# Moving the bf16 casts of a three-part node table from VectorE to ScalarE, in an order staggered by groups

**Profiler page.** How to read it: one execution, slowest core, us unless ns; L and a number is a source line. 1 busy time by engine, 2 the same in 40 slices (tenths; PEclk the granted TensorE clock), 3 DMA queues, 4 the chain that set the end, 5 groups by cost and what they waited for, 6 DMA issues and landing times. The chain is left out here.

```text
span 3709.1 us, 115891 instructions
## 1 busy us (share of the span) xinstructions
PE 3260.0 (88%) x47655; PEld 2835.7 (76%) x47655; DVE 2412.8 (65%) x4263; ACT 1382.6 (37%) x1592; POOL 707.7 (19%) x494
## 2 busy tenths in 40 slices
PE   4766999599859989969989979979988997997997
PEld 3665888599859979968878858867876885886886
DVE  5876995356356554447747757767776775776776
ACT  1003221233233333335534335535543543553553
POOL 0224775175036417300000000000000000000000
PEclk9886998599769999979979959969987996996998
DMA  2223662276048846527826616625643661662564
GB/s 59 110 25 89 167 167 79 61 201 193 31 130 260 265 147 188 183 76 287 295 106 223 203 49 222 211 92 183 222 156 117 217 221 59 211 221 75 203 211 151
DMA packets 239366, 590.15 MB, mean 159 GB/s; under 512 B 56532, under 2 KB 88464, under 8 KB 239140
## 3 DMA queue, kind: packets, MB, share of 16 engines
q1 hardware_dynamic: 199156, 512.82, 41.6%
q10 hardware_dynamic: 20688, 60.92, 4.6%
q0 software_dynamic: 19392, 14.56, 3.7%
HBM read 516.10 MB, written 75.83 MB: 160 GB/s over the span
## 5 line engine op out<-in xcount | busy, mean ns | idle before, releaser
L823 ACT CAST dsthot<-hot 128x1064 f32<-128x1064 bf16 (+1 forms) x484 | 650.4, 1344 | 715.6 <-PE ps L2076 399.0
L832 PEld LDWEIGHTS ps<-parts,codes 125*128 125x128 bf16 x13200 | 546.2, 99 | 194.3 <-issue 171.0
L846 PE MATMUL ps<-dsthot,msg 128*64 128x152 f32 (+1 forms) x6600 | 678.6, 299 | 9.4 <-ACT dsthot L823 6.0
L832 PE MATMUL ps<-parts,codes 125*128 125x64 bf16 (+1 forms) x13200 | 607.1, 204 | 16.1 <-SPq L982 16.1
L846 PEld LDWEIGHTS ps<-dsthot,msg 128*64 128x64 f32 (+1 forms) x6600 | 574.9, 155 | 34.9 <-ACT dsthot L823 12.1
L911 POOL DMA_INDIRECT attr_slots<-attr_in,addr x425 | 548.3, 1290 | 168.5 <-issue 128.3
L1031 DVE TENSOR_TENSOR msg<-ps,pay_on 128x896 f32<-128x896 f32 (+1 forms) x352 | 348.8, 991 | 288.8 <-PE ps L832 272.8
L832 PE MATMUL ps<-parts,hot 125*128 125x64 bf16 (+1 forms) x11550 | 418.5, 198 | 55.2 <-DVE hot L802 37.7
L832 PEld LDWEIGHTS ps<-parts,hot 125*128 125x128 bf16 x11550 | 400.8, 99 | 79.7 <-DVE hot L802 39.0
L2076 PE MATMUL ps<-dsthot,msg 128*64 128x152 f32 x5500 | 417.3, 297 | 2.2 <-DVE msg L2139 2.2
L2052 PEld LDWEIGHTS ps<-acc,parts 64*128 64x128 f32 x5500 | 344.1, 191 | 67.0 <-issue 67.0
(11 more groups left out here) (302 smaller groups left out, 3495.5 us busy)
## 6 DMA issues: line engine op xcount, KB each, us to landing
hot<-dst_hots SPq DMA_DIRECT2D x178, 494.0 KB, 5.0
hot<-dst_hots SPq DMA_DIRECT2D x178, 456.0 KB, 5.9
codes<-src_hots SPq DMA_DIRECT2D x178, 416.0 KB, 3.2
codes<-src_hots SPq DMA_DIRECT2D x178, 384.0 KB, 3.5
parts<-attr_turned SPq DMA_DIRECT2D x112, 448.0 KB, 3.6
codes<-rel_rows SPq DMA_DIRECT2D x44, 800.0 KB
pay<-pay_dram SPq DMA_DIRECT2D x244, 87.5 KB, 4.2
codes<-src_rows SPq DMA_DIRECT2D x22, 800.0 KB
```

Of the source, the lines that this page charges most:

```text
L823: return nc.scalar.copy(dsthot[:, s, 0:b1 - b0, :], dst16[q][:, b0 * WIN:b1 * WIN].rearrange("p (n w) -> p n w", w=WIN))
L832: m = nc.tensor.matmul(where(b - b0), hot_tile(r, b), table[:, b, k, r * width:(r + 1) * width], start=(r == 0 and k == 0), stop=(r == mas ...
L846: m = nc.tensor.matmul(o, lhs(b - b0), dsthot[:, s, b - b0, :], start=begin, stop=end)
```

**Timings so far.**

| | before |
|---|---|
| time, median of 3 | 3716.08 us (3715.99 to 3717.63) |
| profiled execution, its own time | 3710.97 us |
| span of the profile | 3709.1 us |
| busy: TensorE, VectorE, ScalarE, GpSimd | 88%, 65%, 37%, 19% |
| node stage, 3400.0 to 3422.9 us (22.9 us): TensorE, VectorE, ScalarE busy | 17.75, 15.05, 3.80 us |
| TensorE clock granted in that stretch | 0.50 |

**Reference program.**

```python
for l in range(W1.shape[0]):              # 5 layers
    h = _leaky(x @ W1[l] + b1[l]) @ W2[l] + b2[l]
    e = _leaky(edge_attr @ We1[l] + be1[l]) @ We2[l] + be2[l]
    msg = h[src] * e * dot_scale[l]
    agg = jax.ops.segment_sum(msg, dst, num_segments=n)
    out = x + agg * res_w[l]
    mu = jnp.mean(out, axis=-1, keepdims=True)
    var = jnp.mean(jnp.square(out - mu), axis=-1, keepdims=True)
    x = (out - mu) * jax.lax.rsqrt(var + LN_EPS) * ln_g[l] + ln_b[l]
```

**Modification.** ScalarE makes the three casts of each group; VectorE keeps the two subtractions. Each handover has a semaphore of its own for each part: `part_kept[k]` from ScalarE, `part_left[k]` from VectorE. The orders are staggered: behind the bias addition of one group VectorE makes the second subtraction of the group before it and then the first subtraction of this group; ScalarE makes the second cast of the group before, the first of this one and the third of the group before.

```diff
@@ -233,6 +233,8 @@
         pe_seen = sem("pe_seen")
+        part_kept = [sem(f"part_kept{k}") for k in range(PARTS)]
+        part_left = [sem(f"part_left{k}") for k in range(PARTS - 1)]
         ahead_loaded = ctx.enter_context(nc.semaphore("ahead_loaded"))
@@ -1822,6 +1824,20 @@
                 @block.scalar
                 def _(act):
+                    def keep_part(c, k):
+
+                        b0, b1 = C4[c]
+                        act.wait_ge(chunk_ready if k == 0 else part_left[k - 1], c + 1)
+                        nc.scalar.copy(parts_of(D)[:, b0:b1, k, :],
+                                       h[:, b0:b1, :] if k == 0 else wide_n[:, b0:b1, 0:D]).then_inc(part_kept[k], 1)
+
+                    def keep_parts(c):
+                        if c >= 1:
+                            keep_part(c - 1, 1)
+                        keep_part(c, 0)
+                        if c >= 1:
+                            keep_part(c - 1, 2)
+
@@ -1840,6 +1856,11 @@
                             nc.scalar.activation(hid_t[:, b0 * TP:b1 * TP], ps[:, c % 2, 0:(b1 - b0) * TP],
                                                  ACT.Identity, bias=eg[:, C_B1:C_B1 + 1]).then_inc(rz_ready, 1)
+                            if c >= 1:
+                                keep_parts(c - 1)
+                        keep_parts(len(C4) - 1)
+                        keep_part(len(C4) - 1, 1)
+                        keep_part(len(C4) - 1, 2)
@@ -1903,25 +1924,23 @@
-                    def table_parts(c):
+                    def left_of(c, k):
                         b0, b1 = C4[c]
-                        v.wait_ge(chunk_ready, c + 1)
                         rest = wide_n[:, b0:b1, 0:D]
-                        to = parts_of(D)[:, b0:b1]
-                        for k in range(PARTS):
-                            link(nc.vector.tensor_copy(to[:, :, k, :], h[:, b0:b1, :] if k == 0 else rest))
-                            if k < PARTS - 1:
-                                link(nc.vector.tensor_tensor(rest, h[:, b0:b1, :] if k == 0 else rest, to[:, :, k, :],
-                                                             op=ALU.subtract))
+                        v.wait_ge(part_kept[k], c + 1)
+                        nc.vector.tensor_tensor(rest, h[:, b0:b1, :] if k == 0 else rest, parts_of(D)[:, b0:b1, k, :],
+                                                op=ALU.subtract).then_inc(part_left[k], 1)

                     if l is not None:
-                        for c in range(len(C4)):
-                            leaky(c)
-                            if c >= 1:
+                        for c in range(len(C4) + 2):
+                            if c < len(C4):
+                                leaky(c)
+                            if 1 <= c <= len(C4):
                                 table_rows(c - 1)
-                                table_parts(c - 1)
-                        table_rows(len(C4) - 1)
-                        table_parts(len(C4) - 1)
+                            if c >= 2:
+                                left_of(c - 2, 1)
+                            if 1 <= c <= len(C4):
+                                left_of(c - 1, 0)
```

**Effect.** The edit hardly moved the run time (+0.28%).

The changed kernel took 3728.26 us (median of 20, 3711.26 to 3738.31) beside 3715.58 us for the kernel before (median of 20, 3709.98 to 3730.57): a ratio of 1.0028, 95% interval 1.0018 to 1.0038. Slower by 12.7 us, outside the range of the prediction. Single executions of both kernels scatter over 20 us and more, and in both the slower ones are in the main those with a lower mean granted TensorE clock (figures at the end of the experiments).

What follows compares the result with a forecast made beforehand. TensorE was taken to bound the node stages' rounds, so only the VectorE tails counted: 0 to 0.5 us less in a stage, 0 to 2.5 us in five. The forecast was no change that matters, 3715 us, range 3710 to 3720.

Steps and rivals of the forecast that it cites:

- the pace of the rounds: First five rounds of a node stage: TensorE sets the pace, VectorE waits, so three casts a group taken off VectorE save nothing.
- the tail behind the sixth group's bias addition: End of each node stage, 3.78 us of VectorE alone: becomes a two-engine chain, about 0 to 0.5 us less.
- the sum: Five node stages, only their tails counted: 0 to 2.5 us less in all, no new wait in the rounds.
- the estimates for ScalarE's casts: Casts in the node stages, from ScalarE copy times: 0.37 us for 256 columns, 0.21 for 64.
- The way named for a slower kernel: Five node-stage tails: handovers of 0.3 us instead of 0.03, eight adding some 2 us each, 3726 us; chance of slower 0.07.

**Why the prediction was wrong.**

**The node stage was sized rightly.** The prediction had TensorE set the pace of the rounds and only the tail behind the sixth group's bias addition change: 0 to 0.5 us less in a stage, 0 to 2.5 us in five. The trace shows the products unchanged at 2.03 and 1.94 us, the tail at 2.91 us instead of 3.36, and the five node stages 3.1 us shorter in all: 2.3 of it in the tail, as forecast, and the rest between the last cast and the edge stage, which the sum had left as it was. Even the estimates for ScalarE's casts were near: 0.40 us measured for 0.37, 0.24 for 0.21. The Trainium skill's "Trainium Architecture — The Big Picture", "The five engines, in one table", has VectorE up to about three times faster per element at simple arithmetic; here the trace agrees: the same cast of 256 columns took 0.40 us on ScalarE and 0.29 on VectorE, 1.4 times less.

**The way named for a slower kernel did not happen.** The prediction's strongest case for slower, 3726 us, was a handover of 0.3 us between ScalarE and VectorE. It costs 0.03 to 0.04 us. The measured 3728 us lies close to that number for another reason.

**The step that failed: that nothing else moves when a node stage ends 0.6 us sooner.** The sum ended with the node stages and put the edge stages behind them at nothing, without a reason. The changed kernel was 12.7 us slower (ratio 1.0028, 1.0018 to 1.0038; in a second comparison 1.0019, 1.0007 to 1.0031), and the cause that the runs show is TensorE's clock in the edge stages: an edge stage starts at 1.2 GHz (granted 0.50) and goes to 2.4 GHz (1.00) after some microseconds, and in the changed kernel this rise comes late more often. In the first profiles the edge stages took 16.8 us more than before, the node stages 3.1 less. In 50 edge stages of ten profiles the stage took 253.6 to 253.9 us where the rise came 5.5 to 7.2 us behind the first gate matmul (the same instruction in each stage, 4.5 us behind its start), 256.1 to 256.3 us where it came 12 us behind, and 257.1 to 257.7 us (258.35 once) where it came 14 to 15 us behind. That holds in kernels that cast on VectorE and in kernels that cast on ScalarE alike: where the rise was early, the stage took 253.71 us in the kernel before and 253.73 in the changed one. So ScalarE's casts cost the edge stages nothing, and a late rise costs 3.7 us (257.43 us in the mean of 25 stages against 253.72 in the mean of 22). If the whole loss is late rises, 12.7 us and the 3.1 gained are about four more of them in an execution, and by the second comparison (7.1 us and 3.1) about three: an estimate from the times, since only two executions of the changed kernel were traced, with five late rises and with two. The mean granted clock of its executions, traced or not, points the same way: 0.8824 over 20 and 0.8817 over 12, against 0.8840 to 0.8845 for the kernel before.

**Why an earlier end brings a later rise.** The first four edge stages are turns of a loop. There, early rises in two stages running stood 307.20 us apart, whatever the kernel. In the kernel before the first gate matmuls of these stages were 307.1 to 307.6 us apart, so the rise kept its place behind them: 5.93, 5.49, 5.45, 5.51 us. In the second traced execution of the changed kernel they were 306.8 to 307.1 us apart; the rise slipped back from stage to stage, 6.62, 6.89, 7.01 us, and at the next, where 307.20 us more would have put it at 7.4, it was missed and came at 14.19. In the kernel before made 0.4 us longer a stage they were 308.0 apart and the rise slipped the other way, 7.02, 6.23, 5.50, and then, where it would have come at 4.9, 15.10. No early rise was seen below 5.45 or above 7.22 us. The kernel before has the length that fits this spacing; shorter and longer ones leave it on either side. A late rise can keep its place too: in the first traced execution of the changed kernel, with a late rise and so 3.7 us more in every stage, the first gate matmuls were 310.4 to 310.9 us apart and the rises 310.61, and they came 15.0 to 15.3 us behind in all five stages. All this is read from the traces of single executions.

**The length was put to the test.** With one idle instruction added to each node stage of the changed kernel, to give it back its old length, the loss was gone: 1.0001 (0.9989 to 1.0014) with the instruction on ScalarE, 0.9998 (0.9986 to 1.0009) with it on VectorE, both with all casts still on ScalarE and with more work than the change alone. The mean granted clock came back with it, to 0.8843 in both. That shows that the change's loss hangs on when the node stage ends and not on who casts, within the 0.13% of these intervals. With the length as before, one profile had five early rises and another, of an execution 11 us above its kernel's median, five late ones: the length changes how often the rise is late, and not each outcome. Five late rises instead of five early ones are worth 18.5 us (5 by 3.7); the twenty executions of each of the two kernels lie 21 and 27 us apart, and the part ahead of the first changed instruction, which is the same in all kernels, by itself differed by 7 us among the ten traces.

**What stays open.** Making the kernel before shorter without touching its engines (0.55 and 0.8 us a stage) took away its gain, 1.0009 (0.9995 to 1.0023) and 1.0007 (0.9994 to 1.0020) instead of 0.9993 and 0.9989, but did not cost as much as the change. Their intervals overlap those of both comparisons of the change, at the upper end. Whether the changed order of the last groups, with which TensorE ends 0.4 us sooner in a node stage, adds to the late rises where the stage is short was not tried by itself (at the old length it costs nothing, by the padded kernels). For the longer stages a loss beyond the added work is not shown by the times (1.0009, 0.9998 to 1.0020, with 1.0006 of work; 1.0017, 1.0006 to 1.0028, with 1.0007). Whether late rises make up all of the 12.7 us is open as well: among its twenty executions 0.001 of mean granted clock went with 3.7 us, and at that rate the clock that is missing against the kernel before, 0.0016 to 0.0021, is worth 6 to 8 us (an estimate); the clocks of the executions of the kernel before in that same comparison are not on record. Ten matmuls put ahead of the first gate matmul did not bring the rise forward in four of the five stages of the one traced execution, and the loss stayed (1.0033, 1.0020 to 1.0046).

**What to carry to other kernels.**

Where TensorE's clock falls and rises once in every turn of a loop, as here, a stage's length can decide where the next rise lands, and a saving of 0.6 us can cost 3.7 us behind it; look at the granted clock at the head of the stage that follows before counting such a saving. Before blaming the engines of a change for a loss, put its length back with an idle instruction and see whether the loss stays. Moving work between engines off the critical path is worth what the tail gives, here 0.5 us of the 0.6 that a stage got shorter.

**What the runs showed of the hardware.**

The moment of the rise is not fixed by the work: the same 71 matmuls in the same 6.95 us were followed by 2.4 GHz in one edge stage and by 7 us more of 1.2 GHz in the next of the same execution. Over all traces it came 5.45 to 15.43 us behind the first gate matmul of an edge stage. The Trainium skill's "TensorE: Matmul & The Clock Gate", "What's actually happening", says of the window in which the chip watches TensorE that it is free-running, "it doesn't reset when your kernel starts". The traces show the same of the start of a stage: early rises in two stages running stood 307.20 us apart, while the first gate matmuls of these stages stood 306.9 to 308.1 us apart. The same section of the Trainium skill lets the moment of the rise vary by 500 ns either way; here it varied by 10 us, and the measurement decides.

Through the third node stage of the kernel before the granted clock stayed at 0.50, with TensorE busy in all of each 2 us from 2774.74 to 2800.74.
